# Another timetable for the uses of a shared PSUM bank in an attention stage

**Profile.** The page is one execution under the profiler, slowest core; times in us unless marked ns, Lnnn a source line. Parts: engine busy times, 40 slices in busy tenths (PEclk is TensorE's granted clock), DMA queues, the critical chain, the costliest instruction groups (busy, mean ns, idle before and its releaser), DMA issues.

```text
span 1089.1 us, 15893 instructions
## 1 busy us (share of the span) xinstructions
PE 855.7 (79%) x5215; PEld 591.1 (54%) x5215; DVE 647.2 (59%) x1694; ACT 558.3 (51%) x995; POOL 426.7 (39%) x457
## 2 busy tenths in 40 slices
PE   4350699899878888888887887887889867999960
PEld 4350588677544455455554545454555545888850
DVE  5640477685675665655656745657464335777756
ACT  5144477567533255355364444553545636777740
POOL 5777466565620000132122301312112415776663
PEclk9999999899968899899899989999999989999995
DMA  6677267565189000010010000000000143777725
GB/s 181 165 264 198 97 236 235 188 220 180 49 294 379 13 20 1 1 39 1 8 33 1 21 1 1 21 1 6 16 1 21 29 148 122 240 235 247 251 72 202
DMA packets 53687, 120.84 MB, mean 111 GB/s; under 512 B 11243, under 2 KB 24448, under 8 KB 47078
## 3 DMA queue, kind: packets, MB, share of 16 engines
q1 hardware_dynamic: 37568, 100.25, 27.7%
q0 software_dynamic: 9984, 16.96, 4.9%
q10 hardware_dynamic: 6054, 2.63, 0.9%
HBM read 72.65 MB, written 50.79 MB: 113 GB/s over the span
## 4 chain that ended last, share of the span: by engine, by line
PE 57%; DVE 14%; issue 10%; POOL 8%; ACT 6%; DMA 3%; ACTq 1%; POOLq 0%; SPq 0%; DVEq 0%
PE psum L1369 9%; PE psum L1552 9%; PE psum L1576 8%; PE psum L1564 7%; POOL xbuf L559 5%; DVE negmax L1208 5%; PE psum L1554 3%; PE psum L1431 3%; PE psum L1433 3%; PE psum L1432 3%; PE psum L1567 2%; PE psum L1445 2%; PE psum L1446 2%; PE psum L1447 2%; POOL ybuf L568 2%
## 5 line engine op out<-in xcount | busy, mean ns | idle before, releaser
L1208 DVE TENSOR_REDUCE negmax<-psum 128x1 f32<-128x384 f32 (+3 forms) x352 | 214.0, 638 | 202.1 <-PE psum L1554 198.9
L762 ACT ACTIVATE probs<-psum 128x1024 f32<-128x1024 f32 (+3 forms) x256 | 177.3, 705 | 153.3 <-PE psum L1567 152.8
L568 POOL DMA_INDIRECT ybuf<-yb,goes x184 | 196.3, 1067 | 128.9 <-DVE yb L1118 76.2
L1552 PE MATMUL psum<-kT,qT 128*128 128x512 f32 (+1 forms) x352 | 165.6, 508 | 30.5 <-DVE negmax L1208 29.5
L1113 DVE TENSOR_TENSOR h_lo<-h,h_hi 128x512 fp32r<-128x512 f32 x184 | 126.8, 699 | 55.4 <-ACT h L784 53.6
L1564 PE MATMUL psum<-q2T,kT 128*128 128x256 f32 (+3 forms) x512 | 149.8, 378 | 4.3 <-ACT probs L762 3.4
L784 ACT ACTIVATE h<-psum,wr 128x512 f32<-128x512 f32 x172 | 118.1, 687 | 34.1 <-PE psum L1433 33.7
L559 POOL DMA_INDIRECT xbuf<-z,pos x64 | 63.3, 989 | 150.2 <-DVE pos L1019 133.0
L1576 PE MATMUL psum<-probs,v 128*32 128x512 f32 (+3 forms) x1024 | 107.3, 493 | 9.2 <-ACT yT L755 9.1
L1552 PEld LDWEIGHTS psum<-kT,qT 128*128 128x128 f32 x352 | 74.7, 212 | 40.8 <-DVE negmax L1208 39.6
L1554 PE MATMUL psum<-mask,ident 128*128 128x128 bf16 (+2 forms) x352 | 96.1, 273 | 0.0
(11 more groups left out here) (195 smaller groups left out, 1446.4 us busy)
## 6 DMA issues: line engine op xcount, KB each, us to landing
wr<-wsplit SPq DMA_DIRECT2D x43, 1026.5 KB, 5.5
xbuf<-blank SPq DMA_DIRECT2D x74, 260.0 KB, 4.9
xg<-xbuf SPq DMA_DIRECT2D x46, 260.0 KB, 5.0
got<-ybuf SPq DMA_DIRECT2D x10, 512.0 KB, 4.9
probs<-L_ffn_W SPq DMA_DIRECT2D x16, 256.0 KB, 6.6
wsplit<-wr SPq DMA_DIRECT2D x4, 1024.0 KB, 8.2
ybuf<-yb,goes POOLq DMA_INDIRECT x184
X<-L_attn_x SPq DMA_DIRECT2D x8, 256.0 KB, 4.9
```

The source lines that it names most:

```text
L568: pool.indirect_dma_start(ybuf[f], bass.IndirectOffsetOnAxis(ap=goes[:, J % IDS, i:i + 1], axis=0), yb[:, J % YB, i], None, bounds_check=T ...
L762: act.activation(probs[:, j % 2, 2 * pair:2 * pair + 2, 0:n], psum[:, b:b + 2, 0:n], ACT.Exp, scale=SCALE).then_inc(exp_done, 1)
L1208: dve.tensor_reduce(negmax[:, tile, h0:h0 + len(heads)], src, AX_X, ALU.max, negate=True)\
L1552: mm(o, qT[:, g, tile * P:(tile + 1) * P], kT[:, s % 2, heads[0]:heads[-1] + 1, 0:cols], start=True, stop=False)
```

**Old kernel.**

- median of three runs: 1086.33 us (1085.15 to 1089.27)
- the profiled execution: 1091.31 us, span 1089.1 us, mean granted clock 0.927
- TensorE busy: 855.7 us, 79% of the span
- VectorE busy: 647.2 us, 59%
- ScalarE busy: 558.3 us, 51%
- GpSimd busy: 426.7 us, 39%
- chain that ended last: TensorE 57%, VectorE 14%, issue 10%, GpSimd 8%, ScalarE 6%

**Computes.**

```python
x = x + 0.5 * ffn(layernorm(x))        # 8 experts, top 2 of them, hidden width 512
n = layernorm(x)
q, k, v = rope(n @ wq), rope(n @ wk), n @ wv      # 16 query heads, 4 key heads, 8 wide
scores = where(causal, q @ k.T / sqrt(8), -inf)
x = x + softmax(scores) @ v @ wo
x = x + 0.5 * ffn(layernorm(x))
```

**Modification.** The uses of the shared bank stand at other steps, on all engines alike. Queries 2 and 3 of the next sequence go from steps 8 and 10 to 15 and 22; the turned normed input from 12 to 14, the projections from 14 and 15 to 16 and 17; logits from 20 to 23 and ranks from 24 to 26, with the VectorE work that follows them; the last divide of a loop from 28 to 29 and the first stacked query of the next sequence from 29 to 30. The order of the uses is now sorted from these steps. Routing in the last sequence's loop keeps its steps.

```diff
-KEYS_AT, QUERIES_AT = 0, (2, 6, 8, 10)
+KEYS_AT, QUERIES_AT = 0, (2, 6, 15, 22)
...
-    return dict(zip(names, (15, 18, 20, 21, 24, 25, 28, 30) if t < SEQS - 1 else (12, 14, 16, 17, 20, 21, 24, 30)))
-
-
-FIRST_KEYS_AT, FIRST_QUERIES_AT = 3, (4, 6, 14, 22)
+    return dict(zip(names, (15, 18, 23, 24, 26, 27, 29, 30) if t < SEQS - 1 else (12, 14, 16, 17, 20, 21, 24, 30)))
+
+
+FIRST_KEYS_AT, FIRST_QUERIES_AT = 3, (4, 6, 15, 22)
...
+        uses = [(keys_at, "kT", nxt)] + [(queries_at[g], f"qT{g}", nxt) for g in range(GROUPS)]
+        uses += [(3, "uT3", last), (5, "q2T1", t), (7, "aT", last), (9, "y", last), (11, "uT0", t), (13, "q2T2", t),
+                 (14, "nT", nx2), (16, "qkv0", nx2), (17, "qkv1", nx2), (when["turn_z"], "zT", last), (19, "uT1", t),
+                 (21, "q2T3", t), (when["logits"], "logits", last), (when["rank"], "rank", last), (28, "uT2", t),
+                 (30, "q2T0", nxt)]
+        order.extend((name, s) for step, name, s in sorted(uses) if 0 <= s < SEQS)
...
-                    if k == 12 and nx2 < SEQS:
+                    if k == 14 and nx2 < SEQS:
                         take("nT", nx2, (nT, misc()))
...
-                    if k in (12, 20, 28):
+                    if k in (12, 20, 29):
                         divide(t, (k - 12) // 8)
-                    if k == 16 and nx2 < SEQS:
+                    if k == 18 and nx2 < SEQS:
                         rotate(nx2)
...
-                    if k == 23 and nx2 < SEQS:
+                    if k == 25 and nx2 < SEQS:
                         dve.wait_ge(misc_full, full("q2T3", t))
                         stack(nx2, True)
...
-                    if k == 26 and nx2 < SEQS:
+                    if k == 28 and nx2 < SEQS:
                         stack(nx2, False)
...
-                    if k == 27:
+                    if k == 28:
                         turn_u(t, 2)
...
-                    if k == 29 and nxt < SEQS:
+                    if k == 30 and nxt < SEQS:
                         turn_q2(nxt, 0)
```

More of the change, by code:

```diff
@@ L125, in misc_order @@
     order.append(("q2T0", 0))
-    order.extend([("kT", 1), ("qT0", 1), ("q2T1", 0), ("qT1", 1)])
     for t in range(SEQS):
         last, nxt, nx2 = t - 1, t + 1, t + 2
[L129 to L143, removed]
+        keys_at, queries_at = (KEYS_AT, QUERIES_AT) if t else (FIRST_KEYS_AT, FIRST_QUERIES_AT)
+        when = routing_at(t)
+        uses = [(keys_at, "kT", nxt)] + [(queries_at[g], f"qT{g}", nxt) for g in range(GROUPS)]
[4 more added lines that the diff above has]
+        order.extend((name, s) for step, name, s in sorted(uses) if 0 <= s < SEQS)
     order.extend((name, SEQS - 1) for name in ("uT3", "aT", "y", "zT", "logits", "rank"))
@@ L900, in _ @@
                         take_q2(t, 2)
-                    if k == 14 and nx2 < SEQS:
+                    if k == 16 and nx2 < SEQS:
                         take_qkv(nx2, 0)
-                    if k == 15 and nx2 < SEQS:
+                    if k == 17 and nx2 < SEQS:
                         take_qkv(nx2, 1)
```

**Outcome.** Run time went down by 3.0%.

The changed kernel takes 1055.61 us (median of four runs, 1052.66 to 1059.66) against 1087.8 us before (four runs): a ratio of 0.9697, with a 95% interval of 0.964 to 0.9754, so some 33 us less (ratios are the recorded ones, here and below; they can differ a little from the quotient of the medians).

What follows compares the result with a forecast made beforehand. The prediction took TensorE to set the pace, with only its idle time left to win. It summed 1086.3 - 30 + 13 to about 1069 us, between 1056 and 1087.

Steps and rivals of the forecast that it cites:

- 30 us of waits removed: Shared bank, whole kernel: stalls of 5.15 us in one sequence go, so the change can remove 28 to 32 us.
- 13 us given back: End of each sequence: more waiting for maxima or the divide, an estimated 2 us per sequence, 12 to 14 us in all.
- A use of the shared bank one step behind a use that VectorE reads holds TensorE up: Behind y, uT0, uT1 and logits: in-order TensorE stalls of 1.91, 1.58, 1.14 and 0.52 us in one sequence.
- The stall of 2.49 us behind rotate stays, two steps later: Behind VectorE's rotate: the 2.49 us stall was to remain, two steps later, with no gain from it.
- Waits were priced at their own length: Four shared-bank waits: 4.6 us each over five sequences, counted as TensorE idle time; the moved work itself costs the same.
- What the crowded end of a sequence costs: Last seven steps on VectorE: 2 us more per sequence; strongest opposing case 6 us at each end, 1098 us; slower 0.14.
- A stretch of 62 us: Steady stretch of one sequence: TensorE busy 52.58 of 62.00 us, VectorE 41.10, ScalarE 28.12.
- The slack in the last seven steps: VectorE at a sequence's end: the extra 8 us do not fit into the slack of some 5.
- Half of a full sequence's saving: First and last sequences: half the saving of each of six full ones, within the 28 to 32 us removed.

**Why the gain was nearly twice the forecast.**

The forecast was 1069 us: 30 us of waits removed, 13 us given back. Measured were 1055.61 us against 1087.8 us, a ratio of 0.9697. The main cause: the preparation of the sequence after next, moved two steps later, is worth some 40 us by itself (with it alone the kernel took 1046.16 us, ratio 0.9632). It leaves a step free in the bank behind the first attention output, for which TensorE had waited 1.58 us a sequence, and it takes rotate (VectorE's half of the rotary embedding) out of the step in which VectorE also splits the row maxima into a rounded part and a rest, behind which TensorE had waited 2.49 us. In its profiled execution, the shortest of four, the five full sequences have 22.3 us less idle time of TensorE and 19.5 us less busy time for the same matmuls: the second part is TensorE's clock. The two moved queries add some 8 us (with preparation and queries moved the ratio is 0.9554, 0.9498 to 0.961, beside 0.9571 to 0.9694 without the queries: not clear of the noise), and the later routing takes some 15 us back: -40 - 8 + 15 = -33.

**A use of the shared bank one step behind a use that VectorE reads holds TensorE up: right.** The four waits of this kind, 5.15 us a sequence before, are gone in the trace after; one of 0.73 us for maxima took the place of the first. With query 3 alone moved away from behind the attention output, the wait there went from 1.91 to 0.73 us and the kernel's ratio was 0.9888. The Trainium skill, PSUM — Partial Sum Buffer, Engine vs sequencer instructions, says that matmuls start and complete in program order. The trace agrees: while a transpose waited 1.91 us for the residual sum, none of the score products behind it started.

**"The stall of 2.49 us behind rotate stays, two steps later": wrong, and the largest error in the ledger of waits.** It was read as the price of rotate alone, which would move with it. But in the kernel before, the split of the maxima and rotate stood in one step, and VectorE read no maxima for 3.8 us, more than the two banks of score blocks bridge. With rotate alone two steps later the kernel took 1071.8 us against 1091.48 us (recorded ratio 0.9854, some 16 us), and the wait was gone in every full sequence. The timeline of VectorE before showed the two side by side; looking at which pieces of VectorE share a step would have found it.

**Waits were priced at their own length: too little, for want of the clock.** Two sequences of one run, with the same waits for VectorE to 0.01 us, took 66.37 us at a granted clock of 1.00 and 71.72 us at 0.90. Before the change the clock fell to its lower level (1.2 of 2.4 GHz) for several microseconds at a time, for example after the 2.49 us wait: from 592.33 to 596.50 us it was granted 0.59 on average, and a pair of score products took 0.99 us that took 0.59 us earlier:

```profile
569.21 0.59 PE L1564 MATMUL psum<-q2T,kT 128*128 128x384 f32 x2
...
592.83 0.99 PE L1564 MATMUL psum<-q2T,kT 128*128 128x384 f32 x2
```

Time at the lower level, summed over the attention stage as twice the missing clock of each microsecond, in one profiled execution of each kernel:

| kernel | stage | at the lower clock |
|---|---|---|
| before | 551.4 us | 82 us |
| after | 519.2 us | 58 us |
| rotate moved alone | 534.8 us | 68 us |
| query 3 moved alone | 539.8 us | 79 us |
| preparation moved alone (shortest of its four) | 499.7 us | 21 us |
| after, routing put back | 500.3 us | 41 us |

From before to after TensorE's idle time in the stage fell by 20.1 us (551.4 - 470.4 against 519.2 - 458.3) and its busy time by 12.1 us, with the same matmuls (missing records make this good to about 2 us): the second part is the clock, which the forecast left out. It is all of the first sequence's gain of 5.8 us, where the granted clock rose from 0.89 to 0.98. The Trainium skill, TensorE: Matmul & The Clock Gate, Terms, prices throttled time at itself times one minus the clock ratio; an estimate by that page for the two sequences above would be 71.72 x 0.10 = 7.2 us. They differ by 5.4 us, and the measurement decides. Of 13.3 us at or near the lower clock in the slower sequence TensorE was idle for 1.1 us, which explains a part of the difference; the rest is open. What starts a spell is not settled: the sequence of 66.37 us had all the waits for VectorE of the other and no spell. So it is shown that the clock was higher with the preparation moved, but not by which way the timetable raised it.

**What the crowded end of a sequence costs: right in kind, too low in size.** Routing, stacking and the divide were to fill VectorE's last seven steps, so that TensorE waits for maxima or for the divide. Forecast were 2 us a sequence, 12 to 14 us, against some 11 us saved by the free steps of the routing part (1.14 and 0.52 us a sequence): about even. In the trace after, the wait behind VectorE's choice of experts is 2.33 us and the first stacked query waits 1.95 us for the divide, 2.8 us more than before. With routing and the end of the sequence put back to their old steps the kernel took 1040.46 us: this part costs 15 us more than it saves. In the five full sequences TensorE was then idle for 9.0 us less and busy for 7.6 us less, at a granted clock of 0.95 instead of 0.93: here too about half is waits and half the clock.

**The sizes.** A stretch of 62 us was taken for a sequence and 1.8 us for a step. A sequence took 73.2 us, 2.3 us a step with its waits. The slack in the last seven steps was put at some 5 us; 0.6 us in each of them is 4.2. Half of a full sequence's saving was forecast for the first and the last; the last two together gained 0.9 us, and the first 5.8 us, though its waits for VectorE were 7.3 us before and 8.3 us after.

**What to carry to other kernels.**

When one engine waits for another's reader, list what stands together in one step on the reader: two pieces that two buffers bridge singly may not be bridged back to back (here moving one of them by two steps, in one line, gained 16 us). Try the parts of a timetable one by one: of the three here, one gave 40 us, one some 8 us, which is not clear of the noise, and the third took 15 us back. Where TensorE's granted clock lies under 1, price a wait with the clock's share beside it, from two stretches of the same work at both levels.

**What the runs showed that was not expected.**

With rotate moved alone, TensorE's waits for VectorE repeat from sequence to sequence to 0.01 us, yet two sequences of that execution differed by 5.4 us, and TensorE's busy time by 5.6 us, at granted clocks of 1.00 and 0.90. A low clock can also hide waits: with the preparation moved alone, TensorE ran at the lower level just behind the logits of the fourth sequence, and there the wait of 0.52 us for the logits did not show and the one behind choose was 0.82 instead of 1.46 us.
